# Seven shared PSUM banks, routing picks from unnormalised exponentials, another order of the stages and another final sum in a fused attention and mixture-of-experts layer

**Trace summary.** The page is one execution under the profiler, slowest core; times in us unless marked ns, Lnnn a source line. Parts: engine busy times, 40 slices in busy tenths (PEclk is TensorE's granted clock), DMA queues, the critical chain, the costliest instruction groups (busy, mean ns, idle before and its releaser), DMA issues.

```text
span 911.2 us, 20933 instructions
## 1 busy us (share of the span) xinstructions
PE 770.5 (85%) x6078; PEld 687.4 (75%) x6109; DVE 711.7 (78%) x2539; ACT 489.9 (54%) x1284; POOL 517.4 (57%) x489
## 2 busy tenths in 40 slices
PE   3568999999999999999988758999999999999600
PEld 3557788877877787788776647899999999999500
DVE  4567789888988888888876766788888888888434
ACT  4335565655464556555555433567676766666400
POOL 4123334656565655565555465777777777777700
PEclk9679999999999999999999887999999999999855
DMA  3656774568556865676441547988888778878698
GB/s 115 151 149 176 187 198 127 189 187 231 151 185 192 225 145 195 187 208 177 143 105 63 182 144 217 221 163 184 183 180 157 128 131 140 137 137 137 69 390 345
DMA packets 111998, 157.89 MB, mean 173 GB/s; under 512 B 13072, under 2 KB 94992, under 8 KB 111888
## 3 DMA queue, kind: packets, MB, share of 16 engines
q1 hardware_dynamic: 84000, 115.52, 44.5%
q0 software_dynamic: 26736, 36.85, 22.9%
q10 hardware_dynamic: 1152, 4.19, 1.1%
HBM read 74.55 MB, written 81.43 MB: 171 GB/s over the span
## 4 chain that ended last, share of the span: by engine, by line
PE 55%; DVE 19%; issue 10%; DMA 5%; ACT 3%; SPq 3%; POOL 3%; another core or an unknown queue 2%; DVEq 0%; POOLq 0%; ACTq 0%
PE bank L680 28%; PE bank L938 8%; DVE row_max L1255 4%; PE bank L748 3%; PE bank L911 3%; PE bank L720 3%; PE bank L764 3%; DMA acc<-acc_scr 2%; SPq L661 2%; DVE stats L1209 2%; PE bank L926 1%; PE bank L927 1%; PE bank L724 1%; ACT probs L1042 1%
## 5 line engine op out<-in xcount | busy, mean ns | idle before, releaser
L1676 POOL DMA_INDIRECT acc_scr<-yb,token x143 | 228.3, 1596 | 70.2 <-DMA acc_scr<-yb,token 29.0
L1665 POOL DMA_INDIRECT rows_scr<-xn,rows_of x128 | 126.5, 988 | 94.4 <-DVE rows_of L469 63.4
L680 PE MATMUL bank<-wexp,xbT_hi 128*128 (+1 forms) x572 | 152.3, 348 | 8.9 <-issue 4.5
L1255 DVE TENSOR_REDUCE row_max<-bank 128x2 f32<-128x512 f32 (+1 forms) x192 | 127.7, 681 | 24.4 <-PE bank L724 15.0
L1042 ACT ACTIVATE probs<-bank 128x512 f32<-128x512 f32 x192 | 110.1, 604 | 33.3 <-PE bank L764 24.2
L938 PE MATMUL bank<-wexp,upT 112*128 (+3 forms) x572 | 121.2, 305 | 1.0 <-issue 0.7
L720 PE MATMUL bank<-kst,qst 112*128 112x256 f32 (+1 forms) x512 | 97.4, 296 | 21.9 <-DMA kst<-qk_scr 17.9
L680 PEld LDWEIGHTS bank<-wexp,xbT_hi 128*128 128x128 f32 x572 | 94.8, 191 | 15.6 <-issue 11.9
L720 PEld LDWEIGHTS bank<-kst,qst 112*128 112x128 f32 x512 | 78.9, 197 | 35.0 <-DMA kst<-qk_scr 19.1
L1650 POOL TENSOR_SCALAR_AFFINE_SELECT probs<-probs 128x1024 f32<-128x1024 f32 x64 | 71.0, 1109 | 56.3 <-ACT probs L1042 53.3
L680 PE MATMUL bank<-wexp,xbT_lo 128*128 (+1 forms) x286 | 93.0, 325 | 0.0
(11 more groups left out here) (227 smaller groups left out, 2229.3 us busy)
## 6 DMA issues: line engine op xcount, KB each, us to landing
xb<-rows_scr SPq DMA_DIRECT2D x143, 138.0 KB
qk_scr<-ropeds_hi SPq DMA_DIRECT2D x64, 256.0 KB, 2.5
qst<-qk_scr SPq DMA_DIRECT2D x64, 192.0 KB
kst<-qk_scr SPq DMA_DIRECT2D x64, 192.0 KB
acc<-acc_scr SPq DMA_DIRECT2D x24, 512.0 KB, 14.8
st<-in_wexp SPq DMA_DIRECT2D x16, 608.0 KB
qk_scr<-ropeds_lo SPq DMA_DIRECT2D x32, 256.0 KB, 3.0
acc_scr<-zero SPq DMA_DIRECT2D x10, 768.0 KB
```

What stands on the lines that cost most here:

```text
L680: ins = e.matmul(region, stationary(s, k), moving(m, k), start=(j == 0), stop=(j == n - 1), skip_group_check=True)
L1255: e.tensor_reduce(row_max[:, half, h:h + n, i], view, AX.X, ALU.max).then_inc(s_max)
L1665: e.indirect_dma_start(rows_scr[:, :], bass.IndirectOffsetOnAxis(ap=rows_of[b % 2][:, i, r:r + 1].bitcast(U32), axis=0), x2[:, i, :], None ...
L1676: e.indirect_dma_start(acc_scr[j % NACC][:, :], bass.IndirectOffsetOnAxis(ap=token[j % NW][:].bitcast(U32), axis=0), yb[j % NYB][:], None, ...
```

**Old kernel.**

| | before |
|---|---|
| time, median of 3 (lowest to highest) | 913.45 us (912.94 to 915.44) |
| profiled execution: own time, span | 912.97 us, 911.2 us |
| TensorE busy | 770.5 us, 85% of the span |
| VectorE busy | 711.7 us, 78% |
| ScalarE busy | 489.9 us, 54% |
| GpSimd busy | 517.4 us, 57% |
| mean granted TensorE clock | 0.942 of full speed |

**Reference program.**

```python
x = x + attn(layernorm(x)) @ Wo                  # [16, 256, 256], causal, 16 heads
n = layernorm(x)
scores = softmax(n @ Wg.T)                       # 16 experts in 4 groups of 4
sg = scores.reshape(T, 4, 4)
gidx = top_k(sg.max(-1), 2)[1]                   # two best groups
masked = where(group in gidx, sg, -inf)
topi = top_k(masked, 4)[1]                       # four best experts in them
combine[t, topi] = scores[t, topi]
h = silu(n @ W1[e]) * (n @ W3[e])                # for each expert, width 176
y = sum_e combine[:, e] * (h @ W2[e])
z = silu(n @ Ws1.T) * (n @ Ws3.T) @ Ws2.T        # shared expert, width 352
out = x + y + z
```

**Modification.** Attention scores take their banks from the planner's pool, now of seven. The group and expert picks are made from the exponentials, and ScalarE scales them to scores beside the picking. GpSimd makes the normalisation's shift. The expert stage takes each token number straight from the fetched row, sums the picked weight in the picking instruction, and has 12 row buffers for 6, and 3 expert loads for 4. The three final sums are each loaded as soon as its own additions are done, in six pieces for eight. Starts and lengths of the stages are other numbers.

```diff
-NXB, NYB, NST, NW = 6, 6, 4, 10
-NF, TF = 8, 4
+NXB, NYB, NST, NW = 12, 6, 3, 10
+TF = (6, 6, 6, 6, 5, 3)
+NF = len(TF)
+SUMS = [(NBLK - NACC + i) % NACC for i in range(NACC)]
...
-    "attend": ((2.13, 2.82), 19, 20),
-    "maxima": ((1.2, 2.08), 19, 19),
-    "project": ((0, 0.673), 18, 23),
-    "mix": ((2.85, 3.9), 22, 23),
-    "shared": ((4.092, 4.97), 16, 17),
-    "route": ((5.164, 6.4), 35, 35),
+    "attend": ((2.13, 2.804), 19, 20),
+    "maxima": ((1.2, 1.951), 19, 19),
+    "project": ((0, 0.531), 18, 23),
+    "mix": ((2.942, 3.901), 22, 23),
+    "shared": ((4.079, 5.007), 16, 17),
+    "route": ((5.164, 6.34), 33, 33),
...
-SOONER = {"route": [-0.14, -0.28, -0.42], "shared": [0, 0.25, 0.32]}
+SOONER = {"route": [-0.186, -0.331, -0.465], "shared": [-0.028, 0.217, 0.318]}
 TAKES = {
+    "attend": {4 * (u // PASS) + u % PASS: [f"s{u}"] for u in range(4 * PASS)},
...
-    runs += [[B - 1 + 5.28, 0.880 / 8, "tables", B - 1, 8], [0, 0.6 / 10, "load_wqkv", 0, 7], [0.1, 3.4 / 19, "setup", 0, 19],
-             [B - 1 + 2.35, 1.67 / EXPERT_STEPS, "experts", 0, EXPERT_STEPS],
-             [ORDER_AT + 6.09, 0.25 / 6, "order", 0, 6],
-             [B - 1 + 5.0, 1.63 / (5 * AHEAD), "ahead", 0, 5 * AHEAD]]
+    runs += [[B - 1 + 5.144, 0.898 / 8, "tables", B - 1, 8], [0, 0.6 / 10, "load_wqkv", 0, 7], [0.1, 3.4 / 19, "setup", 0, 19],
+             [B - 1 + 2.76, 1.282 / EXPERT_STEPS, "experts", 0, EXPERT_STEPS],
+             [ORDER_AT + 6.217, 0.25 / 6, "order", 0, 6],
+             [B - 1 + 5.0, 1.583 / (5 * AHEAD), "ahead", 0, 5 * AHEAD]]
-    idle, order, bank, last, done = [0, 1, 2, 3, 4], [], {}, [None] * 8, set()
+    idle, order, bank, last, done = [0, 1, 2, 3, 4, 5, 6], [], {}, [None] * 8, set()
...
-            for i in range(NACC):
-                w.wait_ge(d_add[i], 16 * ((NBLK - i + NACC - 1) // NACC))
-            for done in (s_y, s_yb, s_upT, s_weight):
-                w.wait_ge(done, NBLK)
-            for f in range(NF):
-                rows = slice(f * TF * P, (f + 1) * TF * P)
-                for k in range(NACC):
-                    e.dma_start(acc[f][k][:], acc_scr[k][rows, :].rearrange("(p n) d -> p n d", n=TF)
-                                ).then_inc(d_acc[f], 16)
+            for i, k in enumerate(SUMS):
+                w.wait_ge(s_wexp, 2 * E)
+                w.wait_ge(d_add[k], 16 * len(range(k, NBLK, NACC)))
+                for f in range(NF):
+                    if i or f not in OVER_LOADS:
+                        w.wait_ge(s_y, NBLK)
+                    e.dma_start(acc[i][f][:], of_piece(acc_scr[k], f)
+                                ).then_inc((d_last if i == NACC - 1 else d_acc)[f], 16)
...
-                    w.wait_ge(s_exp, n - 1)
+                    ps = free_bank(w, "attend", b, f"s{PASS * g + r}")
...
+                elif k == 7:
+                    w.wait_ge(s_lrec, b + 1)
+                    for i in range(TPB):
+                        e.activation(xn2[b % NXN][:, i, D:D + E], lg[b % 2][:, i, :], ACT.Copy, scale=lsum[:, i:i + 1]
+                                     ).then_inc(s_score)
...
-                elif k == 5:
-                    w.wait_ge(s_rstd[which], b + 1)
-                    for i in range(TPB):
-                        e.tensor_scalar(shift[which][:, i:i + 1], mv[which][:, i, 0:1], rstd[which][:, i:i + 1], -1.0,
-                                        ALU.mult, ALU.mult).then_inc(s_shift[which])
+                    e.tensor_scalar(nmean[which][:], mv[which][:, :, 0], -1.0, None, ALU.mult).then_inc(s_veps[which])
...
-                by_group = score.rearrange("p i (g m) -> p i g m", g=G)
+                by_group = logits[:].rearrange("p i (g m) -> p i g m", g=G)
...
-                e.tensor_copy(token[j % NW][:], x[:, TOKEN:TOKEN + 1].bitcast(I32)).then_inc(s_tok)
...
-                e.scalar_tensor_tensor(out=picked[:], in0=iota_e[:], scalar=pick, in1=x[:, D:D + E],
-                                       op0=ALU.is_equal, op1=ALU.mult).then_inc(s_picked)
+                e.scalar_tensor_tensor(out=picked[j % 2][:], in0=iota_e[:], scalar=pick, in1=x[:, D:D + E],
+                                       op0=ALU.is_equal, op1=ALU.mult, accum_out=weight[j % NW][:]).then_inc(s_weight)
...
-                e.tensor_reduce(weight[j % NW][:], picked[:], AX.X, ALU.add).then_inc(s_weight)
...
+            def scale_and_shift(b, which):
+                w.wait_ge(s_veps[which], 2 * b + 2)
                 e.tensor_tensor(rstd[which][:], veps[which][:], half_pow[:], ALU.pow).then_inc(s_rstd[which])
+                w.wait_ge(s_rstd[which], b + 1)
+                e.tensor_tensor(shift[which][:], nmean[which][:], rstd[which][:], ALU.mult).then_inc(s_shift[which])
```

More of the change, by code:

```diff
@@ L95 @@
                14: ["y1"]},
-    "route": {16: ["rank"]},
+    "route": {14: ["rank"]},
     "order": {0: ["od"]},
@@ L101 @@
 GIVES = {
+    "attend": {4 * (u // PASS) + u % PASS + 1: [f"s{u}"] for u in range(4 * PASS)},
     "project": {9: ["xT"], 11: ["q0"], 14: ["q1"], 17: ["v"]},
@@ L107 @@
                13: ["h11"], 15: ["y1"]},
-    "route": {17: ["rank"]},
+    "route": {15: ["rank"]},
     "order": {5: ["od"]},
@@ L150, in plan @@
         run[6] += 1
-        if stage == "route" and k == 18:
+        if stage == "route" and k == 16:
             done.add(("ranks", b))
@@ L156, in plan @@
         if (stage, b, k) == ("attend", B - 1, n - 1):
-            idle += [5, 6, 7]
-            last[5:] = [("attend", b, "scores"), ("attend", b, "scores"), ("attend", b, "out")]
+            idle.append(7)
+            last[7] = ("attend", b, "out")
     return order, bank, last
@@ L217, in layer_kernel @@
         bank = [ctx.enter_context(nc.psum_tensor(f"bank{i}", [P, 512], F32)) for i in range(8)]
-        SCORES, OUT = (5, 6), 7
+        OUT = 7
         ident = sb("ident", [P, P], F32)
@@ L279, in layer_kernel @@
         veps = [sb1(f"veps{i}", [P, TPB], F32) for i in range(2)]
+        nmean = [sb1(f"nmean{i}", [P, TPB], F32) for i in range(2)]
         shift = [sb1(f"shift{i}", [P, TPB], F32) for i in range(2)]
@@ L329, in layer_kernel @@
         yb = [sb2(f"yb{i}", [P, D], F32) for i in range(NYB)]
-        picked = sb2("picked", [P, E], F32)
+        picked = [sb2(f"picked{i}", [P, E], F32) for i in range(2)]
         weight = [sb2(f"weight{i}", [P, 1], F32) for i in range(NW)]
-        token = [sb2(f"token{i}", [P, 1], I32) for i in range(NW)]
-        st = [sb2(f"st{i}", [P, WE], F32) for i in range(NST)]
-        wexp = sb2("wexp", [P, E * 2 * WE], F32R)
+        part2_weights = ExitStack()
+        st = [sb(f"st{i}", [P, WE], F32, part2_weights) for i in range(NST)]
+        wexp = sb("wexp", [P, E * 2 * WE], F32R, part2_weights)
+        part2_weights.close()
+        part3 = ExitStack()
+        acc = [[sb(f"acc{i}_{f}", [P, n, D], F32, part3) for f, n in enumerate(TF)] for i in range(NACC)]
+        part3.close()
+        OVER_LOADS = [f for f in range(NF) if sum(TF[:f + 1]) * D <= NST * WE]
         part2.close()
-        part3 = ExitStack()
-        acc = [[sb(f"acc{i}_{k}", [P, TF, D], F32, part3) for k in range(NACC)] for i in range(NF)]
-        part3.close()
         d_const, d_zero, d_stage = (sem(f"d_{x}") for x in ("const", "zero", "stage"))
@@ L352, in layer_kernel @@
         d_add = sems("d_add", NACC)
-        d_acc = sems("d_acc", NF)
-        d_out = sems("d_out", NF)
+        d_acc, d_last = sems("d_acc", NF), sems("d_last", NF)
+        d_out = sem("d_out")
         s_stack = sems("s_stack", 2)
@@ L370, in layer_kernel @@
                                         "shared", "base"))
-        s_route, s_lexp, s_token, s_ranked, s_chosen, s_chosen0 = (
-            sem(f"s_{x}") for x in ("route", "lexp", "token", "ranked", "chosen", "chosen0"))
+        s_route, s_lexp, s_lrec, s_score, s_token, s_ranked, s_chosen, s_chosen0 = (
+            sem(f"s_{x}") for x in ("route", "lexp", "lrec", "score", "token", "ranked", "chosen", "chosen0"))
         s_w_hi, s_w = sem("s_w_hi"), sem("s_w")
@@ L375, in layer_kernel @@
         s_counts, s_tab, s_tab_pe = (sem(f"s_{x}") for x in ("counts", "tab", "tab_pe"))
-        (s_xb_turned, s_tok, s_picked, s_xbT_hi, s_xbT, s_weight, s_hidden, s_silu, s_up, s_up_turned, s_upT_hi,
+        (s_xb_turned, s_xbT_hi, s_xbT, s_weight, s_hidden, s_silu, s_up, s_up_turned, s_upT_hi,
          s_upT, s_y, s_yb, s_part, s_sum) = (sem(f"s_{x}") for x in (
-             "xb_turned", "tok", "picked", "xbT_hi", "xbT", "weight", "hidden", "silu", "up", "up_turned", "upT_hi",
+             "xb_turned", "xbT_hi", "xbT", "weight", "hidden", "silu", "up", "up_turned", "upT_hi",
              "upT", "y", "yb", "part", "sum"))
-        ROUTE = 16
-        PICKED, PLACED = 13, 14
+        ROUTE = 14
+        PICKED, PLACED = 11, 12
         TAB_OFF, TAB_ROW, TAB_PICKS = 13, 15, 16
@@ L408, in given_back @@
             if stage == "attend":
-                return {"scores": (s_exp, 4 * PASS * B), "out": (s_oT, 4 * B)}[name]
```

(132 more changed lines are left out.)

15 lines of the change are left out of this document (5 added, 10 removed).

**Estimate beforehand.** TensorE was taken to set the pace in the attention flow and expert blocks, and transfers to bound the end. Gains of 5 + 3 + 3 + 2 = 13 us gave 900.5 us, range 888 to 911 us.

**Effect.** Change in run time: +0.61%.

The changed kernel takes 920.29 us, median of 25 executions (912.33 to 924.91); the kernel before, on the same chips, 914.16 us (911.06 to 917.32). The ratio is 1.0061, with a 95% interval of 1.0045 to 1.0077: slower by about 6 us. The profiled execution took 916.89 us, with a span of 915.2 us, 4.0 us above that of before.

A forecast was written before the change was run, and what follows sets the result against it.

The forecast's parts named there:

- The steady flow: Attention while sequences flow: seven pooled banks, shorter routing chain and earlier tables cut thinly spread waits, gaining 2 us.
- Where attention runs out and routing feeds the blocks: Between 500 and 550 us: the same changes recover 3 us of TensorE's 16 idle us.
- VectorE's lighter expert blocks: Expert blocks: VectorE loses a 159 ns reduction and 153 ns copy per block; 3 us gained, as TensorE holds the path.
- The final sum: Kernel's end: one sum's load starts some 4 us earlier, beside the last additions, and the final serial piece shrinks; 5 us.
- The named danger: Attention: pooled score matmuls wait for banks, some 20 us over 16 sequence periods, ending about 921 us; slower given 0.11.
- all four gains: Final sum 5 us, expert blocks 3 us, attention's run-out into routing 3 us and steady flow 2 us: 13 us.

**Why the prediction was wrong.**

The forecast was 900.5 us, faster by 13 us; the measured time was 920.29 us, slower by 0.6%. What made the kernel slower is TensorE's clock in the attention flow, which the forecast left out. The new order of the stages puts two waits of TensorE, for a sequence's normalised attention output and for the next sequence's normalised input, next to each other once a sequence, and behind most of these pairs the granted clock is 0.50 for some 3.4 us. In the kernel before it was 1.00 from 61.1 to 508.2 us; in the kernel after, 30.7 us of that flow ran at half clock. Half of that, about 15 us, is an estimate of what it cost. With matmuls put into those two waits the clock between 113 and 440 us was 1.00 again and the ratio to the kernel before went from 1.0061 to 0.9937, some 11 us back; the same matmuls in the kernel before cost 9 us. This is the shown cause of the loss. It is not the whole distance to the forecast: with the clock held up the kernel took 908.98 us, still some 8 us above 900.5 us.

The Trainium skill, "TensorE: Matmul & The Clock Gate", section "HAM oscillation — how this bites in real kernels", tells of a kernel whose clock falls again at every tile because TensorE waits there each time, and prices time at the low level at half its length. The trace agrees in that the low stretches recur with the sequences, and by that price 30.7 us cost 15.4 us, an estimate, beside some 11 us that came back, the added matmuls' own time already paid. It differs in the waits: that section has them at some 3 to 5 us each, but waits of 1.14 and 0.60 us were followed by the low clock here, and the measurement decides.

Step by step:

- *The steady flow would gain 2 us from freer banks and fewer waits.* This step failed. TensorE's total of named waits between 113 and 440 us hardly changed, but its shape did. Before (us in total, times, longest us), then after:

```profile
PE bank L687 <- issue: 6.6, 6, 1.6
PE bank L736 <- DVE row_max L1255: 4.1, 10, 0.4
PE bank L720 <- DVE row_max L1255: 2.6, 4, 1.4
```

```profile
PE bank L703 <- DVE o_sb L1296: 9.1, 8, 1.2
PE bank L703 <- issue: 4.5, 7, 1.2
PE bank L703 <- ACT xn L999: 4.3, 5, 1.5
```

  The short waits for VectorE's maxima are gone; those for the two operands to be turned stand together. The forecast counted idle time and took the clock of 1.00 for given, which put the cost of a lower one at nothing. Attention ended 8.4 us later instead of 2 us earlier. Since the low clock is estimated at 15 us, the changes may have gained some 7 us otherwise; no run shows that by itself.
- *Where attention runs out and routing feeds the blocks, 3 us would be gained.* Not so: from the last turn of attention outputs to the last scatter of routed rows it is 65.4 us before (505.1 to 570.5 us) and 67.6 us after (513.5 to 581.1 us), 2.2 us more. There, too, the granted clock was lower, 0.73 for 0.83 between 500 and 550 us. Whether this lower clock is what cost the 2.2 us stays open.
- *VectorE's lighter expert blocks would give 3 us.* From the last scatter to the last block it is 280.9 us before and 280.4 us after: 0.5 us. TensorE held the path, as the forecast said; it overrated what was left beside it. VectorE was relieved by less, too: the copy (153 ns) and the reduction (159 ns) are gone, but the picking instruction that also sums brings a second one, so that a block costs 234 + 83 for 227 + 159 + 153 ns, 222 ns less where 312 ns were counted on. The two after (busy us, mean ns, idle before):

```profile
L1525 DVE SCALAR_TENSOR_TENSOR picked<-iota_e,picks_of,xb 128x16 f32<-128x16 f32 x116 | 27.1, 234 | 3.0
...
L1525 DVE DVE_READ_ACCUMULATOR picked<-iota_e,picks_of,xb 128x1 f32 x116 | 9.6, 83 | 0.0
```

- *The final sum would give 5 us.* Right in mechanism and nearly in size: 6.1 us between the two traces, 5.7 us between traces with the old sum put back alone (some 4 us by the ratios). The chain of the kernel after (start us, us, what) shows when the last addition and the last piece of the loads land, at 879.6 and 908.4 us:

```profile
870.40 9.19 DMA acc_scr<-yb,xb
...
886.66 21.75 DMA acc<-acc_scr
```

  The last addition takes 9.2 us for 3.8 us before, since the early loads run beside it: with the old sum put back, and no load before the last addition has landed, it takes 3.7 us again. The early start pays for that.
- *The named danger was score matmuls that wait for pooled banks and end at about 921 us.* It gave the right side for a wrong reason, and that its time came out is luck. Between 113 and 440 us nothing held the score matmuls up, as the zeros at the ends of their rows in the kernel after show (busy us, mean ns, idle before):

```profile
L780 PE MATMUL bank<-qst,kst 114*128 114x512 f32 x86 | 37.5, 457 | 0.0
...
L780 PE MATMUL bank<-qst,kst 114*128 114x256 f32 x86 | 23.0, 349 | 0.0
```

  With two banks kept for the scores and all else as changed the kernel took 930.28 us, ratio 1.0151, with 14.4 us of waits for exponentials: beside the new starts and ends of the stages pooling helps. The danger's sum was wrong, too: 20 us on 913.45 us less the final sum's 5 us is 928 us; about 921 us needs all four gains.

The sum of the measured parts is 8.4 + 2.2 - 0.5 - 6.1 = 4.0 us, the difference of the two spans. Against the forecast gains of 2, 3, 3 and 5 us that is 17 us too much: 10.4 in the attention flow, 5.2 behind it and 2.5 in the expert blocks, less the 1.1 us that the final sum gave beyond its 5. Over all executions the difference is larger, about 6 us, and they scatter more than before: the fastest, 912.33 us, had a mean granted clock of 0.937, the slowest, 924.91 us, 0.921.

**What to carry to other kernels.**

When TensorE is the pace, read the granted clock stretch by stretch beside the idle time, since the total of idle time does not tell it: 18 us of 327 idle came with a clock of 1.00 in the kernel before and 0.97 in the kernel after, and 28 us with 0.99 when five stages had their old starts and ends. A change that reorders stages should be judged by where it puts TensorE's waits. Filling such a place with matmuls whose result is overwritten tells whether the clock is what is lost, and the same matmuls in a kernel whose clock does not fall tell what they cost by themselves. Bank sharing and stage numbers belong together here: with either taken back alone the kernel took 1.5% more than the kernel before, and with only the start and end of one stage taken back 5% more.

**What the runs showed of the hardware.**

- Two waits of 1.14 and 0.60 us, close together, were followed by a granted clock of 0.50, although TensorE was busy throughout in the microsecond before them. With two banks for the scores alone a single wait of 1.78 us was. In the kernel before single waits of 1.6 us, at 224 us, and of 1.70 us, at 465 us, left the clock at 1.00, and in the kernel after so did a pair of 1.21 and 0.52 us at 407 us. What decides between these cases the runs do not settle.
- Putting matmuls of 512 columns, about 0.24 us each, into the waits kept the clock at 1.00 over 327 us, and the kernel with more work was the faster one.
- The last indirect addition of 128 rows into DRAM took 3.8 us to land without loads beside it, and 9.2 us beside the first loads of the final sum.
- On VectorE, an instruction that also writes its sum showed as two: 234 ns and 83 ns.
